# Projection turns of a causal layer spread over the neighbouring batch, the rows' root at another step, and the first round's q and k read in halves

### Which function is being tuned?

```python
x = x + 0.5 * ffn(layernorm(x))     # f0: causal attention + 4 experts
x = x + attn(layernorm(x))          # at: full attention with rope
x = x + 0.5 * ffn(layernorm(x))     # f1: as f0
# in ffn, ahead of the experts:
h = rms(x, n1_w)
q, k, v = rms(heads(h, wq), qn_w), rms(heads(h, wk), kn_w), heads(h, wv)
scores = where(causal, q @ k.T * 8 ** -0.5, -inf)
ao = softmax(scores) @ v @ wo.T ; ao[:, :, :32] = 0 ; x = x + ao
# in attn: q and k are normed by head and turned by rope; every key counts
```

### Which lines change?

For the batches 2, 3, 10 and 11 the first two fills (X and Q0 of the first half) and the first normalisation move to the last round of the cycle before, and their other fills take other turns; the two Y fills of cycle 8 and the transposes for them move too. In the causal layers rows_1, the root on ScalarE and rows_2 move from round 3 to round 1, the root from step 4 to step 7; the mask of step 7 is made before what follows a drain. In the opening, the semaphore of the AHEAD writes is split by halves of the tokens, EQ and EK of round 0 are loaded by halves, the first half as soon as its own writes have landed, and scores of the first half wait only for it. VectorE does the second batch's statistics before it copies V of the first.

```diff
-IN_MASKED_ROUNDS = (("X", 0), ("Q0", 0), ("Q1", 0), ("V", 0), ("X", 1), ("Q0", 1), ("Q1", 1), ("QT", 0), None, ("KT", 0),
-                    ("QT", 1), ("KT", 1), ("V", 1))
+WHOLE = {(0, 0): "X0", (0, 1): "Q00", (0, 2): "Q10", (0, 3): "V0", (1, 0): "X1", (1, 1): "Q01", (1, 2): "Q11", (1, 3): "QT0",
+         (2, 1): "KT0", (2, 2): "QT1", (2, 3): "KT1", (3, 0): "V1"}
+BEGUN = {(0, 0): "Q10", (0, 1): "V0", (0, 2): "X1", (1, 0): "Q01", (1, 1): "Q11", (1, 3): "QT0", (2, 1): "KT0", (2, 2): "QT1",
+         (2, 3): "KT1", (3, 0): "V1"}
+def begins_ahead(k):
+    return k in (2, 3, 2 * B + 2, 2 * B + 3)
...
-            fills = {divmod(n, 4): (what[0], k, what[1]) for n, what in enumerate(IN_MASKED_ROUNDS) if what}
+            fills = {turn: (what[:-1], k, int(what[-1])) for turn, what in (BEGUN if begins_ahead(k) else WHOLE).items()}
+            if begins_ahead(k + 1):
+                at = ((3, 2), (3, 3)) if cycle == 2 * B else ((3, 1), (3, 2))
+                fills |= {at[0]: ("X", k + 1, 0), at[1]: ("Q0", k + 1, 0)}
...
-        fills |= {(3, 2): ("Y", cycle - 1, 0), (3, 3): ("Y", cycle - 1, 1)}
+        at = ((2, 0), (3, 1)) if cycle == 2 * B else ((3, 2), (3, 3))
+        fills |= {at[a]: ("Y", cycle - 1, a) for a in range(2)}
...
+        def reads_of(r):
+            return 16 * N_READS * (r // 2 + r % 2)
+        def read_first(eng, w, a):
+            E_, of = ((EQ, q_rows), (EK, k_rows))[w]
+            heads = of[0, :, :, a * GW:(a + 1) * GW].rearrange("(g p h d) s t -> g h p (d s) t", g=HGS, p=2, h=2)
+            for hh in range(2):
+                eng.dma_start(E_[SLOT * hh:SLOT * hh + D * SLOTS, 0, :, a * GW:(a + 1) * GW],
+                              heads[0, hh, :, :, :].rearrange("p r t -> r p t")).then_inc(first_read[a], 16)
...
-            for a, w in ((0, 0), (0, 1), (1, 0)):
-                write(sp, 0, a, w, AHEAD, written_ahead)
+            write(sp, 0, 0, 0, AHEAD, written_ahead[0])
+            write(sp, 0, 0, 1, AHEAD, written_ahead[0])
             shifts_of(0)
-            sp.wait_ge(written_ahead, 16 * 12)
+            write(sp, 0, 1, 0, AHEAD, written_ahead[1])
+            sp.wait_ge(written_ahead[0], 16 * 6)
             sp.wait_ge(written, 16 * 2)
-            read(sp, 0, 0)
+            read_first(sp, 0, 0)
+            sp.wait_ge(written_ahead[1], 16 * 6)
+            read_first(sp, 1, 1)
+            read_first(sp, 0, 1)
...
-                        pe.wait_ge(copied[r % 2], 16 * N_READS * (r // 2 + 1))
+                        if r == 0:
+                            pe.wait_ge(first_read[0], 16 * 4)
+                        else:
+                            pe.wait_ge(copied[r % 2], reads_of(r))
                     c, i, off, _ = STEPS[causal_of(r)][n]
+                    if (r, c, h) == (0, 1, 0):
+                        pe.wait_ge(first_read[1], 16 * 4)
...
-            pe.wait_ge(first["rest"], 4)
...
-                    if n == (4 if causal else 1):
+                    if n == 1 and not causal:
                         return rows_root(k)
+                if k < CYCLES and k not in (B, B + 1) and r == 1 and n == 7 and causal:
+                    return rows_root(k)
...
-            write(act, 0, 1, 1, AHEAD, written_ahead)
-            act.wait_ge(written_ahead, 16 * 12)
+            write(act, 0, 1, 1, AHEAD, written_ahead[1])
+            act.wait_ge(written_ahead[0], 16 * 6)
             act.wait_ge(constant, 16 * 4)
-            read(act, 0, 1)
+            read_first(act, 1, 0)
...
-                    if (r, turn) == (0, 2):
+                    if (r, turn) == ((0, 0) if causal and begins_ahead(k) else (0, 2)):
                         normalise(k, 1)
...
-                if (r, turn) == (3, 1) and B <= cycle - 1 < 2 * B:
+                if (r, turn) == ((0, 3) if causal else (3, 1)) and B <= cycle - 1 < 2 * B:
...
-                    if (r, turn) == ((3, 0) if causal else (2, 3)):
+                    if (r, turn) == ((1, 0) if causal else (2, 3)):
                         rows_1(k)
-                    if (r, turn) == (3, 1):
+                    if (r, turn) == ((1, 2) if causal else (3, 1)):
                         rows_2(k)
-                    if (r, turn) == (3, 3) and LAYERS[(cycle + 1) // B][1]:
+                    if (r, turn) == ((2, 0) if begins_ahead(k) else (3, 3)) and LAYERS[(cycle + 1) // B][1]:
                         normalise(k, 0)
...
-                        if n and not (causal and n in (2, 3)):
+                        if n and not (causal and n in (2, 3, 7)):
                             mask(r, n)
+                        if causal and turn == 1:
+                            mask(r, 7)
                         if turn is not None:
                             work_after(cycle, hg, turn)
...
+            maxima(0)
+            dve.wait_ge(x_loaded[1], 16)
+            for t in range(TB, 2 * TB):
+                row_statistics(t)
+            rows_1(1)
             dve.wait_ge(cleared, 5)
...
-            maxima(0)
+            rows_2(1)
+            normalise(1, 0)
```

More of the change, by code:

```diff
@@ L323, in build @@
         written = sem("written")
-        written_ahead = sem("written_ahead")
+        written_ahead = [sem(f"written_ahead{a}") for a in range(2)]
+        first_read = [sem(f"first_read{a}") for a in range(2)]
         copied = [sem(f"copied{k}") for k in range(2)]
@@ L354, in write @@
                 for par in range(2):
-                    eng.wait_ge(copied[par], 16 * N_READS * HGS * (k - 1) // 2)
+                    eng.wait_ge(copied[par], reads_of(HGS * (k - 1) - 2 + par))
             of = (q_rows, k_rows)[w]
@@ L725, in project_first, with project_first_values @@
                         ins.then_inc(first["turned"], 1)
+            def project_first_values():
                 for a in range(2):
@@ L734, in _ @@
             over_limit = pe.value_load(over[0:1, 0:1], min_val=0, max_val=1)
-            pe.wait_ge(first["rest"], 4)
-            pe.wait_ge(first["v_used"], 2)
-            pe.wait_ge(cleared, 9)
             def rest_of(large):
@@ L743, in rest_of @@
                 if large:
-                    maxima(0)
+                    maxima(0, (first["rest"], 4), (cleared, 9))
+                project_first_values()
+                pe.wait_ge(first["rest"], 4)
+                pe.wait_ge(first["v_used"], 2)
+                pe.wait_ge(cleared, 9)
                 attend(0, large)
@@ L1549, in _ @@
             assert made == N_CONSTS + N_LATE, made
-            for k in range(1, B):
+            for k in range(2, B):
                 dve.wait_ge(x_loaded[k], 16)
@@ L1553, in _ @@
                     row_statistics(t)
[L1554 to L1557, removed]
             dve.wait_ge(cleared, 9)
```

### What did one profiled run look like?

How to read it: one execution, slowest core, us unless ns; L and a number is a source line. 1 busy time by engine, 2 the same in 40 slices (tenths; PEclk the granted TensorE clock), 3 DMA queues, 4 the chain that set the end, 5 groups by cost and what they waited for, 6 DMA issues and landing times.

```text
span 1519.1 us, 27267 instructions
## 1 busy us (share of the span) xinstructions
PE 1436.0 (95%) x10368; PEld 541.1 (36%) x10368; DVE 756.3 (50%) x2014; ACT 1270.0 (84%) x1584; POOL 323.1 (21%) x471
## 2 busy tenths in 40 slices
PE   3899999999999999999999999999999999999999
PEld 3222222236666532212222222223222322365656
DVE  6565665445667622422432442346766654454543
ACT  2899999985555579999999999999999999856564
POOL 3334342100021303301401420114343421000000
PEclk8899999999999999999999999999999999999999
DMA  5442524100000211221230231132414232000000
GB/s 182 125 134 59 148 51 134 49 1 1 0 1 22 74 40 44 69 72 25 67 93 25 67 93 25 46 100 54 144 50 134 71 114 49 1 11 12 8 14 14
DMA packets 67774, 92.10 MB, mean 61 GB/s; under 512 B 6320, under 2 KB 43440, under 8 KB 67504
## 3 DMA queue, kind: packets, MB, share of 16 engines
q1 hardware_dynamic: 67140, 89.59, 20.4%
q10 hardware_dynamic: 492, 0.66, 0.2%
HBM read 48.55 MB, written 41.68 MB: 59 GB/s over the span
## 4 chain that ended last, share of the span: by engine, by line
PE 32%; ACT 19%; issue 13%; DVE 2%; ACTq 0%; POOL 0%; POOLq 0%; DVEq 0%
ACT probs L811 19%; PE PS L653 10%; PE PS L572 7%; PE PS L595 5%; PE PS L665 5%; PE PS L482 2%; PE PS L487 1%; PE PS L500 1%; PE PS L622 0%; PE PS L637 0%; PE PS L496 0%; DVE QS L1104 0%; DVE rest L1106 0%; ACT guess L778 0%; PE PS L477 0%
## 5 line engine op out<-in xcount | busy, mean ns | idle before, releaser
L811 ACT ACTIVATE probs<-PS 128x1024 f32<-128x1024 f32 (+2 forms) x1152 | 1019.8, 1077 | 37.7 <-PE PS L595 29.6
L572 PE MATMUL PS<-probs,V 128*9 128x512 f32 (+3 forms) x5120 | 588.0, 531 | 16.5 <-DVE oT L1161 6.2
L595 PE MATMUL PS<-EQ,EK 64*128 64x512 bf16 (+3 forms) x2560 | 391.6, 352 | 42.6 <-ACT probs L811 12.4
L595 PEld LDWEIGHTS PS<-EQ,EK 64*128 64x128 bf16 x2560 | 101.0, 93 | 540.3 <-ACT probs L811 486.0
L850 ACT ACTIVATE probs<-PS 128x512 f32<-128x512 f32 x208 | 122.0, 597 | 138.2 <-PE PS L653 137.8
L1161 DVE STREAM_TRANSPOSE oT<-PS 128x512 f32<-128x512 f32 x96 | 68.7, 716 | 269.3 <-PE PS L572 269.0
L653 PE MATMUL PS<-probs,w_ffn 128*128 128x512 f32 x320 | 145.6, 594 | 0.0
L572 PEld LDWEIGHTS PS<-probs,V 128*9 128x9 f32 x5120 | 76.8, 88 | 184.1 <-issue 139.5
L653 PE MATMUL PS<-QS,w_ffn 128*128 128x512 f32 x288 | 135.3, 596 | 0.0
L1646 POOL TENSOR_SCALAR_AFFINE_SELECT probs<-probs 128x512 f32<-128x512 f32 (+1 forms) x106 | 63.2, 600 | 301.6 <-ACT probs L811 301.6
L1577 POOL TENSOR_TENSOR turn_a<-nq 128x256 f32<-128x256 f32 x88 | 55.6, 661 | 327.2 <-DVE nq L1085 326.5
(11 more groups left out here) (153 smaller groups left out, 980.7 us busy)
## 6 DMA issues: line engine op xcount, KB each, us to landing
EQ<-q_rows SPq DMA_DIRECT2D x96, 224.0 KB
EK<-k_rows SPq DMA_DIRECT2D x94, 224.0 KB
q_rows<-QS SPq DMA_DIRECT2D x22, 384.0 KB, 2.9
k_rows<-QS SPq DMA_DIRECT2D x22, 384.0 KB, 3.0
q_rows<-QS SPq DMA_DIRECT2D x22, 256.0 KB, 2.3
k_rows<-QS SPq DMA_DIRECT2D x22, 256.0 KB, 2.3
q_rows<-QS SPq DMA_DIRECT2D x22, 128.0 KB, 1.8
k_rows<-QS SPq DMA_DIRECT2D x22, 128.0 KB, 1.8
```

What stands on the lines that cost most here:

```text
L572: ins = nc.tensor.matmul(O_sums[BLOCK * h:BLOCK * h + D + 1, off:GW], V[:, k % 2, i, HH * (r % HGS) + h, :], probs[:, slot, col:col + GW - ...
L595: ins = nc.tensor.matmul(PS[:, unit.bank + j, col:col + w], EK[rows_of, r % 2, pair, i * P:(i + 1) * P], EQ[rows_of, r % 2, pair, c * GW + ...
L811: nc.scalar.activation(probs[:, unit.slot:unit.slot + unit.banks, 0:unit.width], PS[:, unit.bank:unit.bank + unit.banks, 0:unit.width], AC ...
```

### How long did it take before?

| | |
|---|---|
| time, median of 3 | 1521.39 us (1521.33 to 1521.46) |
| the profiled execution: its time, its span | 1520.78 us, 1519.1 us |
| TensorE busy | 1436.0 us (95%) |
| ScalarE busy | 1270.0 us (84%) |
| VectorE busy | 756.3 us (50%) |
| GpSimd busy | 323.1 us (21%) |
| ScalarE's exponentials of the scores (L811) | 1019.8 us, 1152 of them |

### What happened to the run time?

Change in run time: -0.44%.

The changed kernel takes 1515.53 us (median of 6, 1514.29 to 1516.05) against 1521.43 us (6 runs, 1521.1 to 1522.66) for the kernel before: a ratio of 0.9956, 95% interval 0.9947 to 0.9966. That is 5.9 us less.

What follows compares the result with a forecast made beforehand. Opening bound by the path through the DMA queues; causal layers by ScalarE, nearly full and idle only where TensorE is late. Gains 4 (opening) + 1 (turns) + 2 (mask) = 7 us, to 1514.4 us, range 1509.5 to 1519.

Steps and rivals of the forecast that it cites:

- Opening, 4 us net: Before the first scores: earlier, halved reads bring them at about 37 us, 4.5 us gained, 0.5 lost afterwards.
- The half us counted as lost behind the opening: After the first scores: 0.5 us lost at the second half or at round 1's read.
- Mask, 2 us: Causal layers, step 7: mask made before the cast, up to 0.47 us in each of six projecting cycles, about 2 us.
- The prediction's 0.47 us per cycle: Step 7's mask: the cast no longer ahead of it, worth up to 0.47 us in each projecting cycle.
- Turns, 1 us: Causal layers: spread fills remove adjacent projections in rounds 0 and 1, add two to round 3; 1 us over both.
- The way by which the time was to end slower: Round 3's fills and early root each stall about a microsecond per projecting cycle, round 1's read loses opening's gain: 1525 us; slower 0.06.
- The 24.5 us: Both causal layers: the most to be had from ScalarE's waits, leaving out the opening's 4.9 us.
- The early root: Causal layers, on ScalarE: costs the same as before and should find its values ready.

Runs made afterwards that it cites:

- the opening alone: Kernel before plus only the change's opening (halved first reads, split semaphore, second batch's rows first, V's products later): 1517.83 us against 1522.03.
- the causal part alone: Kernel before plus only the causal layers' part (turns of the fills, root of the rows, mask of step 7), old opening: 1518.5 us, ratio 0.9981.

### Why was the prediction right, and where its terms were off?

The forecast was 1514.4 us, within 1509.5 to 1519, and faster by more than 0.2%; measured were 1515.53 us, 0.44% faster. **The main cause of the gain is the opening, up to the first scores: by traces it is 4.3 us shorter (12.6 us in the mean of five kernels with halved reads, 16.9 in three without), and the opening's part put into the old kernel alone took 1517.83 us against 1522.03.** The rest comes in the causal layers: 2.0 us by one mask on VectorE that is made sooner (alone it took 1520.08 us against 1522.03), and 0.9 us by the new turns of the projection, the bulk of the diff, and the earlier root. Those parts make 7.2 us; the whole change gained 5.9.

- *Opening, 4 us net: the sum holds, both of its terms were mis-sized.* The prediction had the first read start at 32 us, 3 us earlier, when the writes of its own half have landed. It started at 32.8 to 34.0 us; counted from the first write that is 1.8 us earlier (8.1 us in the mean of three kernels against 9.9). That step failed: it followed the writes of q and k and left out the rows of shifts, which the read of q needs as well. These are issued behind the first half's k; with the read put directly behind them in the queue, the queue stood idle for another 2.6 us until they had landed. The trace of the kernel before held it already: there SyncE's queue waited for the shifts until 34.8 us,

```profile
SPq L436 <- DMA q_rows<-SH: 2.9, 1, 2.9
```

  (line, what it waited for, total, times, longest), and only 0.2 us more for ScalarE's write of the second half's k. So leaving out that last write, without the shifts being issued earlier, could win 0.2 us at the start of the read and not 3. The other term was too small: half the bytes were to land in 5 us instead of 6.5; with halved reads the first scores came 3.7 to 4.7 us after the read in five kernels, with whole reads 6.5 to 7.5 us in three. The second error made good the first; that the net came out at 4 is in this part luck. The half us counted as lost behind the opening is not seen as such: neither the second half nor round 1's read held TensorE. ScalarE's first wait in round 0 grew from 1.31 to 1.52 us, but it was 1.53 us with the old opening and the new causal layers too; it goes with TensorE's granted clock (0.69 in the first 9 us before, 0.63 and 0.65 in these two).
- *Mask, 2 us: right.* With the mask moved alone, TensorE's wait in round 2 fell from 0.98 to 0.64 us in six cycles, and each causal layer became 1.0 us shorter; with the mask at its old place in the changed kernel they were 2.1 us longer. The prediction's 0.47 us per cycle was an upper bound; 0.34 came.
- *Turns, 1 us: right.* In three pairs of kernels that differ in the turns and the root, the two causal layers are 0.9 us shorter with the new ones. The waits of rounds 0 and 1 fell by 0.8 us a cycle, and one of 0.5 us came up in round 3. The way by which the time was to end slower, a stall of about a microsecond in round 3, was thus real at half that size, and rounds 0 and 1 gave back more. (The 24.5 us that the prediction set as the most to be had in these layers are 24.7 by its own numbers; nothing hangs on it.)
- *The early root: its wait was judged right.* No wait of ScalarE's log or exponential for VectorE was added in the causal rounds. What the root brings apart from the turns was not tried.
- *Left out: the clock.* The prediction has no term for TensorE's granted clock. In the profile of the changed kernel the first 16 exponentials took 0.4 us longer than before (15.9 against 15.5 us, granted clock 0.63 against 0.69 in the first 9 us) and the full attention 0.4 us longer (clock 0.57 for 4 us). These 0.8 us are most of what lies between 7.2 and 5.9; the openings with halved reads, which range from 11.6 to 13.1 us, can cover the rest. Why the clock differs from profile to profile stays open.

The new order of VectorE's work and of the writes in the opening starts the read sooner; that it makes the kernel faster is not shown. With the reads halved but the old order kept, the kernel took 1519.6 us and not 1517.83, but the intervals (0.9976 to 0.9995 and 0.9964 to 0.9985) overlap, and in the traces the opening is 13.1 against 12.8 us. In that trace the first read was issued 9.4 us after the first write instead of 8.1, since the shifts were issued 5.7 us after the first write instead of 4.1: they stand behind the second half's q there, and VectorE's mark that releases them behind the copies of V. The later read landed faster, 3.7 us against 4.7 to the first scores.

### What carries over to other kernels?

List every write that a read waits for, the small ones too, before saying when the read can start: here two writes of 32 KB decided it, and the queue's own row of waits named them. Where one consumer needs only half of a transfer at first, split the read: the first matmul came 4.3 us after the issue instead of 7. Work that is spread more evenly over a pipeline with a short buffer mostly moves its waits, so count the new ones against the old: 0.2 us a cycle were left here. A short operation that another engine waits for, put ahead of one that nobody waits for, brought twice as much with three lines. And before comparing long stretches of two profiles, take out the pieces in which the granted clock differs: in the changed kernel's profile 0.8 us of clock hid the 0.9 us of the turns.

### What did the runs show of the hardware?

The same three writes took longer to issue where two queues issued side by side. In the kernel before, SyncE's three writes of q and ScalarE's three of k hardly overlapped and took 1.25 and 1.31 us to issue; in the changed kernel they ran side by side from 31 us on and took 2.98 and 2.36 us, with the opening alone 2.42 and 2.11. That the second queue is the cause is not shown: in the kernel before, SyncE's queue by itself took 1.38 us for three writes of q of 96 to 288 KB and then, right behind them, 2.59 us for three of k of the same sizes. The Trainium skill says in "DMA: Bandwidth & Descriptors", section "Issuing engines are not separate DMA queues", that transfers from several engines run on the same 16 DMA engines and interleave, and that issuing them at once only saves time on the issuing engine. No run here shows on which of these a write ran; of the saved time little is seen: 3.0 and 2.4 us side by side against 2.6 us (1.25 + 1.31) in a row.

TensorE's granted clock fell for a moment where the full attention begins, in two of the eight profiles (the whole change and the causal part alone). Stretches of 4 us, with TensorE's busy time first and the granted clock behind GpSimd's; the kernel before, then the changed one, at the same place of the program:

```profile
548.00:552.00 4.00, 3.61 (x26) 0.71 (x26) 0.00 (x0) 4.00 (x6) 0.00 (x0) 1.00 0.02 4
...
544.00:548.00 4.00, 3.72 (x18) 0.48 (x22) 0.10 (x1) 3.68 (x5) 0.00 (x0) 0.57 0.01 4
```

The clock was mostly at 1.2 GHz there and not at 2.4. In the 4 us ahead TensorE was busy for 2.49 us and idle for the rest; in the kernel before it was busy for 2.31 us in the 4 us ahead, and the clock stayed. Eight products with V took 1.90 us against 1.05, and the full attention was 0.4 us longer (485.3 against 484.9 us). What lets it happen in one kernel and not in another was not tried.
